# Later mask tiles, fewer filler matmuls and another order of weight splits in a four-stage attention and expert kernel

### What is the reference?

```python
x = x + _L0_xattn_ref(_layernorm(x), ctx_1024, ...)
x = x + _L0_ffn_ref(_layernorm(x), gate_w, expert_bias, w1, w2)          # silu(x @ w1[e]) @ w2[e], top 2
x = x + _L1_xattn_ref(_layernorm(x), ctx_1024, mask, Wq, Wkv, Wo)         # softmax(where(mask, q k^T * SCALE, -inf)) v
x = x + _L1_ffn_ref(_layernorm(x), Wg, alpha, ln_w, ln_b, fc1_w, ...)     # gelu(ln(x) @ fc1_w[e] + b) @ fc2_w[e], top 2
```

### What does the change do?

Three places are touched. Of the matmuls ahead of turn_x, whose product is not used, 12 are left of 22. In expert layer 0 the mask of the first batch is loaded two blocks later and its four tiles are worked on after the scatters of blocks 34 to 37 and no longer 32 to 35 (of 0 to 38). On VectorE take_in of block 1 stands ahead of the last splits of w2; in layer 1, where DVE_LAST has four experts, the first of them is split ahead of take_in of block 0. In layer 0, where DVE_LAST has two experts, both stay behind and now follow both take_in calls.

```diff
--- before.py
+++ after.py
@@ -1009,7 +1009,7 @@
             pe.wait_ge(s["k_lo"], 2)
             v_proj(2, av[:])
             v_proj(3, xb[:])
-            for _ in range(22):
+            for _ in range(12):
                 nc.tensor.matmul(tp[0][:], ctx_hi[:, 0, 0:P], ctx_hi[:, 0, 0:S], start=True, stop=True)
             pe.wait_ge(s["xn_ready"], TB)
             for k in range(KD):
@@ -1686,7 +1686,7 @@
             for n in range(WL, NB):
                 sp.wait_ge(s["up_done"], 4 + 2 * (n - WL) + 2)
                 load_w1(n)
-                if first and n == NB - TB - 6:
+                if first and n == NB - TB - 4:
                     m.first_mask(sp)
                 if first and n == WL + 1:
                     sp.dma_start(raw[:, 0:4, :].rearrange("p (k h) j -> p k (h j)", k=KD),
@@ -1745,8 +1745,8 @@
                 if n + GATHERS < NB:
                     gather(n + GATHERS)
                 scatter(n)
-                if first and NB - TB - 3 <= n < NB - 3:
-                    m.first_mask_tile(pool, n - (NB - TB - 3))
+                if first and NB - TB - 1 <= n < NB - 1:
+                    m.first_mask_tile(pool, n - (NB - TB - 1))
                 if not first and n + LANES < NB:
                     take_gate(n + LANES)
 
@@ -2120,10 +2120,13 @@
                     dve.wait_ge(gate_in[j % LANES], turn(j, LANES) * 16 + 16)
                     V.tensor_scalar(y[j % LANES][:], yb[:], gate_slot[:, ds(n, 1)], None, ALU.mult).then_inc(s["y_ready"], 1)
 
+            ahead = len(DVE_LAST) - 3
+            for e in DVE_LAST[:max(ahead, 0)]:
+                weights_low(e)
             take_in(0, 0)
-            for e in DVE_LAST:
+            take_in(1, 1)
+            for e in DVE_LAST[max(ahead, 0):]:
                 weights_low(e)
-            take_in(1, 1)
             hidden_low(0, 0)
 
             row_of = lambda rows, t: rows[:, ds(t, 1), :].rearrange("p a d -> p (a d)")
```

### What did one profiled run look like?

One profiled execution on the slowest core, in us unless ns is written; L12 is line 12 of the kernel. 1 busy time (PEld: TensorE's weight loads), 2 busy tenths in 40 slices (PEclk: granted clock), 3 DMA queues, 4 the chain that ended last, 5 costly groups with the idle time before them and its releaser, 6 DMA issues. The chain is left out here.

```text
span 1000.7 us, 19663 instructions
## 1 busy us (share of the span) xinstructions
PE 894.3 (89%) x6196; PEld 791.3 (79%) x6197; DVE 625.6 (63%) x1395; ACT 517.0 (52%) x1107; POOL 435.8 (44%) x374
## 2 busy tenths in 40 slices
PE   5899999868899998679899998987689999999995
PEld 4798988637899986468787887875379999999995
DVE  6875452485466676688787787865764454444543
ACT  5645141343344453597676776655545555555552
POOL 1374241005466672755363362210145556555542
PEclk9999999878899999799999999997789999999998
DMA  8721000465666748601020000008936766667762
GB/s 299 234 85 43 1 1 1 126 206 173 225 228 229 258 138 230 131 22 43 2 64 22 22 22 1 28 1 263 338 113 204 210 196 192 200 202 208 204 182 42
DMA packets 69651, 134.74 MB, mean 135 GB/s; under 512 B 8112, under 2 KB 51760, under 8 KB 64464
## 3 DMA queue, kind: packets, MB, share of 16 engines
q1 hardware_dynamic: 56240, 110.27, 32.8%
q0 software_dynamic: 13344, 23.63, 10.6%
HBM read 109.08 MB, written 21.64 MB: 131 GB/s over the span
## 5 line engine op out<-in xcount | busy, mean ns | idle before, releaser
L1903 PEld LDWEIGHTS d_hps<-d_xg_t,d_xw 128*128 128x128 f32 x1248 | 148.5, 195 | 6.8 <-DVE d_xg_t L2084 4.0
L1903 PE MATMUL d_hps<-d_xg_t,d_xw 128*128 128x128 f32 x1248 | 149.1, 279 | 4.7 <-DVE d_xg_t L2084 3.7
L1807 ACT ACTIVATE x<-d_hps,b 128x128 f32<-128x128 f32 x312 | 88.9, 368 | 121.3 <-PE d_hps L1903 121.3
L879 POOL TENSOR_SCALAR c_prob<-c_prob,c_rinv 128x1024 f32<-128x1024 f32 x64 | 72.0, 1142 | 127.7 <-DVE c_rinv L1338 127.3
L1913 PE MATMUL d_yps<-d_w,d_hid_hi 128*128 x312 | 115.2, 402 | 0.0
L1732 POOL DMA_INDIRECT out_x<-d_y,d_take_slot x39 | 63.1, 1619 | 104.3 <-DVE d_y L2121 94.6
L2084 DVE TENSOR_SCALAR d_xg_t<-d_take,ln_w,ln_b 128x128 f32<-128x128 f32 x78 | 28.4, 406 | 97.8 <-PE d_take L1892 86.3
L1345 DVE TENSOR_TENSOR c_pt_lo<-c_tp,c_pt_hi 128x512 fp32r<-128x512 f32 x128 | 82.1, 682 | 6.0 <-ACT c_pt_hi L1167 5.7
L1903 PEld LDWEIGHTS b_hps<-b_xg_t,b_w 128*128 128x128 f32 x624 | 78.4, 198 | 6.4 <-issue 3.1
L1903 PE MATMUL b_hps<-b_xg_t,b_w 128*128 128x128 f32 x624 | 79.3, 282 | 4.0 <-issue 2.8
L977 PE MATMUL c_tp<-const,c_prob 128*128 128x128 f32 x512 | 69.4, 278 | 13.6 <-DVE c_pt_lo L1345 11.9
(11 more groups left out here) (376 smaller groups left out, 2190.0 us busy)
## 6 DMA issues: line engine op xcount, KB each, us to landing
d_xw<-in_w SPq DMA_DIRECT2D x39, 1024.0 KB
b_w<-in_w SPq DMA_DIRECT2D x47, 512.0 KB, 7.6
d_w<-in_w SPq DMA_DIRECT2D x8, 1024.0 KB, 11.9
a_raw<-in_ctx_t SPq DMA_DIRECT2D x8, 512.0 KB, 7.3
a_raw<-in_ctx SPq DMA_DIRECT2D x8, 512.0 KB, 4.2
ybuf<-a_zero SPq DMA_DIRECT2D x2, 2048.0 KB
k_stage<-in_ctx_t SPq DMA_DIRECT2D x12, 256.0 KB, 3.1
rows<-b_xn_all SPq DMA_DIRECT2D x1, 2048.0 KB, 12.8
```

What stands on the lines that cost most here:

```text
L879: nc.gpsimd.tensor_scalar(prob[w][:], prob[w][:], rinv[:, w:w + 1], 1.0, ALU.mult, ALU.mult).then_inc(s["prob_ready"], 1)
L1807: op = nc.scalar.activation(hid[q][:, h * FH + c, :], src[:, c, :], ACT.Gelu_apprx_tanh, bias=b1[:, ds(e, 1), h * FH + c])
L1903: mm = nc.tensor.matmul(hps[j % 2][h][:, c * P:(c + 1) * P], w1[j % WL][:, k, at:at + P], xg_t[j % 2][:, k, :], start=(k == 0), stop=(k == ...
```

### How fast was the old version?

| what | value |
|---|---|
| median of 3 runs | 1002.62 us (1001.79 to 1002.74) |
| the profiled execution | 1002.74 us, span in the trace 1000.7 us |
| PE busy | 894.3 us (89%) |
| DVE, ACT, POOL busy | 625.6, 517.0, 435.8 us |
| mean granted TensorE clock | 0.955 |
| chain that ended last, by engine | PE 27%, DVE 3%, issue 1% |
| expert layer 0, blocks | about 232 to 375 us of the span |
| attention of stage three | about 375 to 680 us |
| expert layer 1, blocks | about 726 us to the end |

### Faster or slower?

Run time went up by 0.66%.

The changed kernel took 1006.76 us (median of 7 runs, 1002.62 to 1014.56), the kernel before 1002.62 us (median of 7): 4.1 us more. The record lists 15 executions of the changed kernel in all (median 1008.94 us, 1002.62 to 1015.48). The ratio of the two kernels is 1.0066 with a 95% interval of 1.0040 to 1.0094, which is 4.0 to 9.4 us with 6.6 in the middle: slower, clear of noise.

A forecast was written before the change was run, and what follows sets the result against it. TensorE was taken to pace the expert blocks, the change acting at three hand-overs where it waits. Terms 1.4 + 1.0 - 0.5 + 0.9 = +2.8 us gave about 1005.4 us, in 8 of 10 cases 1001.4 to 1008.6.

The forecast's parts named there:

- hand-over: Before stage three, last scatter through reload, sums and normalisation to turn_x: 1.4 us later plus 1 us for the clock.
- the last scatter 2.6 us: End of layer 0: four slots after block 34 put the last scatter at about 378.5 us, 2.6 us later.
- turn_x 1.4 us later: Before stage three: normalised rows come at about 393.0 us, so turn_x starts 1.4 us later than before.
- 1 us for the clock: Ahead of turn_x: TensorE idles some 4 us, granted clock falls to 0.5 for 3 to 4 us, costing about 1 us.
- The slot: GpSimd, end of layer 0: a scatter with a mask tile behind it takes 3.70 us, against 3.41 us per block.
- 22 fillers hold turn_x back by 1.1 us: Before stage three: filler matmuls hold turn_x back by 1.13 us; with 12 of them this is saved.
- a gain of 0.5 us: Layer 1: first down starts about 0.9 us earlier than 741.73; a clock dip could take this back, counted as -0.5.
- the forecast 0.9 us: Layer 0: two splits of 1.2 us after take_in of block 1 move the first down from 238.70 to about 239.6.
- The two terms for the splits: First down of each expert layer: -0.5 us counted in layer 1, +0.9 us in layer 0.

### Why was the prediction wrong: right direction and place, hand-over sized at less than half?

The kernel became slower by a ratio of 1.0066 (1.0040 to 1.0094), from 1002.62 to 1006.76 us by the medians of 7 runs (4.1 us; the ratio, with 15 runs of the changed kernel on record, says 6.6 us, 4.0 to 9.4), where 1005.4 us, 2.8 us more, was forecast.

**Main cause.** A mask tile on GpSimd between the last scatters of layer 0 holds back the last scatter, and with it the reload of the expert results, the normalised rows and GpSimd's own sums. The last scatter started 5.09 us after the first key projection of stage three and not 0.65 us, and turn_x (TensorE's transposes of the normalised rows) 22.47 us after it and not 16.30. At the first transposition of the last expert layer's rows the three kernels with tiles between the last scatters (the change, the mask's move alone, the change with 44 fillers) were still 3.5 to 7 us behind four other kernels with parts of the change (357.86 to 360.33 us after the first key projection against 353.32 to 354.37), and the kernel before had taken 349.92 us. The last block's result had been ready 5.24 us before its scatter started (376.01 and 381.25 us). With the mask put back and all else as changed the kernel took 1003.34 us beside 1003.53 us before (ratio 0.9988, 0.9969 to 1.0008); with the tiles moved behind the last scatter 1002.62 beside 1002.04 us (1.0008, 0.9985 to 1.0031); with them left between the scatters and only more filler 1007.04 us (1.0053, 1.0035 to 1.0071). With the mask's move alone it took 1006.66 us beside 1003.53 us (1.0023, 0.9999 to 1.0047). That is less than half of the ratio of the whole change, with intervals that just overlap; whether the mask's move makes the whole loss or needs the other parts for some of it stays open.

**The step that failed: the size of the delay at the hand-over.** The prediction had the last scatter 2.6 us and turn_x 1.4 us later, and with 1 us for the clock it put the whole hand-over at 2.4 us.
- The slot, a scatter with a mask tile behind it on GpSimd, was taken as 3.70 us; the four slots from 365.33 to 381.25 us took 3.98 us each on the mean, one of them 4.46 us where GpSimd's pass and VectorE's subtraction ran side by side. The trace of the kernel before had such a slot too: its tile ahead of this scatter made 4.38 us from the one at 368.42 us.

```profile
372.80 1.05 POOL L1724 DMA_INDIRECT ybuf<-b_y,b_row_slot  x1 [0.27 <-issue]
```

- The key projection began 10.8 us after block 34's scatter (365.33 to 376.16 us) and not the 11.6 us that the prediction's numbers imply. Measured from the key projection, the last scatter came 4.4 us later, not 2.6.
- From the last scatter to the reload it was assumed that 2.50 us stays. It took 4.28 to 4.59 us in all three kernels with tiles between the last scatters and 2.50 us in the five others. That is 1.9 us more which was not foreseen.
- So the reload came 6.2 to 6.5 us later against the key projection. Some of it is given back. The fillers no longer hold turn_x (1.1 us), and VectorE's first sum followed the reload by 3.39 to 3.53 us in the three kernels with tiles between the last scatters, by 5.43 to 5.48 us in the three with the mask in its old place and another part of the change, and by 3.82 us before. turn_x came 21.61 to 22.47 us after the key projection in the former three, and 16.30 to 17.97 us in the four with the mask in its old place: about 5 us late on the mean (6.2 us against the trace of the kernel before, which is the earliest of these four) and not 1.4. The last scatter's own 4.4 us is the largest part.

The last scatter's transfer (changed kernel, DMA view, 382 to 385 us, 40 slices of the stretch) and the same view of the kernel before, 376 to 379 us, which holds the last two:

```profile
GB/s 0 0 0 0 0 0 0 0 0 0 218 382 273 273 437 218 55 0 0 0 0 0 0 0 0 0 0 0 0 0 55 0 0 0 0 0 55 0 0 0
q0 software_dynamic: 48, 0.13, 12.9%
q8 instruction: 1, 0.02, 3.2%
```

```profile
GB/s 492 273 437 382 110 0 0 0 0 0 0 0 0 0 0 0 0 0 0 382 328 328 382 273 55 110 0 0 0 0 0 0 0 0 0 0 0 0 0 0
q0 software_dynamic: 95, 0.26, 24.0%
q14 instruction: 1, 0.01, 0.8%
```

In the changed kernel one packet of queue q8 (instructions) goes just ahead of the scatter's, and the last few of the scatter's 48 packets come 1 us and more behind the rest (the two lone slices; the view of the microsecond from 384 us counts three); before, they come together. The same coincidence is in all three slow-reload kernels, and in none of the others at that scatter. That the instruction packet holds them back is inferred; no run moved it. The Trainium skill, "DMA: Bandwidth & Descriptors", section "Why a DMA increments its semaphore by 16 and not by 1", says that each DMA engine taking part adds its count behind its own data, so the last engine decides when a waiter goes on; that fits a reload which waits for a few late packets.

**The clock.** The prediction added 1 us for a fallen clock behind TensorE's wait. The fall was real and larger: behind 8.26 us without work the granted clock was 0.50, the lower of its two levels (1.2 GHz), in every stretch of four microseconds from 396 to 408 us and not for 3 to 4 us only, and turn_x to the first scores took 7.81 us against 5.78. But most of the loss does not hang on it: with 44 fillers the clock stayed at 1.00, the stage took 5.83 us, and the kernel still took 1007.04 us beside 1002.04 us (1.0053). Of the 2.8 us by which the first scores came earlier there than in the changed kernel, counted from the key projection, 1.5 us were left at the transposes of the probabilities, as these now waited 2.44 us for GpSimd, whose sums start with the same late rows. The Trainium skill, "TensorE: Matmul & The Clock Gate", section "What's actually happening", tells of a full and a half clock, and that an idle TensorE gets the half; the traces agree. What they add is this kernel's own: what the filler saves by the clock is lost in part where another engine ends the next wait.

**The filler.** That 22 fillers hold turn_x back by 1.1 us was right: it followed the start of the normalisation by 2.51 us with 22 and, with fewer fillers as the only change, by 1.44 us with 12. With the mask moved, 22 fillers end 5.86 us ahead of the rows, so this gain is not to be had there. On its own it was not visible in the time (ratio 1.0001, 0.9978 to 1.0024).

**Layer 1's splits.** In the last expert layer VectorE takes the second tile ahead of three of its four splits of w2, and a gain of 0.5 us was forecast. The first product with w2 (down) came 15.17 to 16.86 us after the first product with w1 (up) in the five kernels with the new order and 14.84 to 14.89 us in the three with the old: a loss of 1.2 us on the mean (16.06 less 14.87). The prediction let VectorE take the second tile as soon as it was turned; in four of the five traces the take came 2.3 to 3.0 us after that (733.76 to 736.73 us with the new order alone), and three splits of 2.2 us stand behind it. Before, four splits filled just that time. What VectorE waits for is not known to the profile; ScalarE, which waits for the first up, went on within 0.1 us of it in all four traces (736.66 us in this one), so it is a wait that both share, and its cause stays open. The delay is not made good later: from the first transposition of this layer to the end of the span it took 276.35 to 277.51 us with the new order and 275.40 to 275.51 us with the old.

**Layer 0's splits.** From the first up to the first down it took 7.21 us with the order alone and 6.18 us before, so the forecast 0.9 us is there, but no loss is left of it at the end of the layer: from the first up to the first key projection it took 137.28 to 142.98 us in the five kernels with the new order and 140.92 to 143.52 us in the three with the old. In one pair of traces the place is seen: a few blocks on TensorE waits while the DMA engines are full, and it went on at 253.3 us in both the kernel before and the one with the new order alone, where the first down was 1.7 us later. The order alone took 1005.65 us beside 1003.53 us (1.0007, 0.9984 to 1.0031): no difference that is clear. The two terms for the splits, -0.5 and +0.9 us, both missed, in opposite directions (1.2 us lost, and no loss seen), so that they cancel in part in the sum; that is luck.

### What carries over to other kernels?

Side work on an in-order queue belongs behind the last item that others wait for, or so early that the queue has drained: with four slots of 3.98 us against blocks of 3.41 us each tile put the scatters further behind. In the kernel before, three scatters without a tile between them followed the last tile and caught up, so that the last one started 0.65 us after the key projection. Price such a delay to the last consumer of the chain, here GpSimd's sums, and not to the first engine seen idle, since of what TensorE won back there (2.8 us) the next wait took about half. A slot is priced by the slowest of its kind in the trace (4.38 us) as well as by the one nearest at hand (3.70 us). A late start in front of a stretch where the DMA engines are full may cost nothing.

### What did the runs show of the hardware?

- VectorE's sums of two operands from SBUF and one scalar took 0.87 us a pair alone and 2.23 and 2.55 us a pair while GpSimd's passes over 128x1024 ran. The Trainium skill, "SBUF — State Buffer", section "SBUF: two separate sides", has VectorE (in an operation with two SBUF inputs) and GpSimd block each other on one port pair for whole instructions; the trace agrees. GpSimd's pass, too, took up to 1.57 us where it takes 1.04.
- A scatter of 128 rows took 2.50 us from its start to the reload that waits for it in five kernels of eight, and 4.28 to 4.59 us in the three where an instruction packet and a few late packets show beside it.
- The same kernel's executions spread over 5.6 to 13.7 us (the kernel before: 998.6 to 1012.3 us in 35 runs), so a difference of 2 us can't be told in one run, while stages repeat to some hundredths (2.50 us five times).
